# Local-attention transformer on one core: band mask as 64x32 tiles, scores in two halves of TensorE's queue, and new orders on every engine

## The diff under test

- The mask is written by eight matmuls of 64 rows by 32 columns of weights and 512 moving columns, one for each window and each of even and odd heads; `band16` holds a second copy of the band turned by 64 rows for the tiles whose queries lie in the other half.
- `scores(u)` becomes `scores(u, 0)` (mask and blocks 0 to 3) and `scores(u, 1)` (blocks 4 to 7), with the V0 projection and, in some steps, `transpose_x` between them.
- Every engine's `step` has a new order, with other lags: the FFN's up-projections 0, 0, 1, 1, 2 stand in the step of lag 8, and the first half of the exponentials moves to the step of the scores. PSUM banks of the chunks are dealt out anew, and the pipeline has one step fewer.
- Both copies of pT move from ScalarE to VectorE, the copies of v's second half and oT's second half from VectorE to ScalarE.

```diff
@@ -67,7 +67,7 @@
     k = np.array(WINDOW_START)[q // WIN] + np.arange(SPAN)[None, :]
     band = np.where((k <= q) & (q <= k + WIN), 0.0, MASKED).astype(np.float32)
     ident = np.eye(P, dtype=np.float32)
-    return (0.5 * rope).astype(np.float32), np.concatenate([band, ident], 1)
+    return (0.5 * rope).astype(np.float32), np.concatenate([band, ident, np.roll(band, P // 2, 0)], 1)
 
 
 def build(nc, x_d, ctx_d, xw_d, xv_d, bv_d, wqkv_d, qk_scale_d, wo_d, w1_d, w2_d, vec_d, rope_d, const_d, out_d):
...
@@ -88,10 +88,10 @@
     qks = sb("qks", [P, 2, E])
     rope_base = sb("rope_base", [P, 4, E])
     rope = sb("rope", [P, 2, 4, E])
-    consts = sb("consts", [P, SPAN + P])
+    consts = sb("consts", [P, SPAN + P + SPAN])
     ident = consts[:, SPAN:SPAN + P]
     ident16 = sb("ident16", [P, P], BF16)
-    band16 = sb("band16", [P, BLOCKS, SPAN], BF16)
+    band16 = sb("band16", [P, 2, BLOCKS, SPAN], BF16)
     zeros = sb("zeros", [P, B])
     half_shift = sb("half_shift", [P, 1])
     threes = sb("threes", [P, 2 * H])
...
@@ -141,13 +141,13 @@
 
     ps = nc.alloc_psum_tensor("ps", [P, 8, 512], F32)
 
-    QKV_BANK = [0, 1, 0, 1, 0, 1]
-    TQ_BANK = [4, 5, 5, 4]
-    TP_BANK = [5, 4]
-    GATE_BANK = [1, 0, 1]
-    VALUE_BANK = [0, 1, 0]
+    QKV_BANK = [0, 0, 1, 1, 0, 0]
+    TQ_BANK = [5, 4, 4, 5]
+    TP_BANK = [5, 5]
+    GATE_BANK = [1, 1, 1]
+    VALUE_BANK = [0, 0, 1]
     O_BANK = [6, 7]
-    Y_BANK, D_BANK, X_BANK, XH_BANK = 7, 7, 6, 5
+    Y_BANK, D_BANK, X_BANK, XH_BANK = 7, 6, 6, 4
     S_BANK = [2, 3]
 
     def sem(name):
...
@@ -190,7 +190,7 @@
 
 
 
-    FIRST_STEP, LAST_STEP = -7, 103
+    FIRST_STEP, LAST_STEP = -7, 102
 
     def live(s, lag):
         return 0 <= s - lag < UNITS
...
@@ -408,16 +410,20 @@
                     i = tr(ps[:, TQ_BANK[c], k * P:(k + 1) * P], t1[:, c, k * P:(k + 1) * P], ident)
                 i.then_inc(tq_ps[c], 1)
 
-            def scores(u):
-
-
-                for c in range(4):
-                    if c in (Q1, K1):
+            def scores(u, h2):
+
+
+                for c in (2 * h2, 2 * h2 + 1):
+                    if c in (Q0, Q1):
                         pe.wait_ge(tq_ready[c], u + 1)
-                for odd in range(2):
-                    mm(ps[:, S_BANK[odd], :], ident16[:], band16[:].rearrange("p c w -> p (c w)"), start=True, stop=False,
-                       skip_group_check=True)
-                for c in range(BLOCKS):
+
+                for g in range(P // WIN if h2 == 0 else 0):
+                    for odd in range(2):
+                        r, q = slice(E * odd, E * odd + E), slice(WIN * g, WIN * g + WIN)
+                        rows = slice(E * odd + WIN * (g % 2), E * odd + WIN * (g % 2) + WIN)
+                        mm(ps[q, S_BANK[odd], :], ident16[r, rows], band16[r, int(g // 2 != odd)].rearrange("p c w -> p (c w)"),
+                           start=True, stop=False, skip_group_check=True)
+                for c in range(4 * h2, 4 * h2 + 4):
                     for g in range(P // WIN):
                         for odd in range(2):
                             r, q = slice(E * odd, E * odd + E), slice(WIN * g, WIN * g + WIN)
...
@@ -494,85 +500,82 @@
                 i.then_inc(f_y_ps, 1)
 
             def step(s):
-                if due(s, 9):
-                    bank_free_of_quad(s, f_gate, 9, FCH, -2)
-                    ffn_up_gate((s - 9) // QUAD, 2)
-                if due(s, 9):
-                    bank_free_of_quad(s, f_gate, 9, FCH, -1)
-                    ffn_up_value((s - 9) // QUAD, 0)
+                if live(s, 0):
+                    bank_free(s, (v_ready[1], 2), (rope_done[Q0], 1))
+                    bank_free_of_quad(s, f_h, 9, FCH, -1)
+                    project(s - 0, K0)
                 if due(s, 9):
                     bank_free_of_quad(s, f_gate, 9, FCH)
-                    ffn_up_value((s - 9) // QUAD, 1)
+                    ffn_up_value((s - 9) // QUAD, 2)
+                if live(s, 3):
+                    bank_free(s, (pt_ready[0], 3), (tq_ready[Q0], 2))
+                    transpose_p(s - 3, 1)
+                if live(s, 1):
+                    bank_free_of_quad(s, f_xhT, 8, 1)
+                    transpose_qk(s - 1, K0)
                 if due(s, 9):
-                    bank_free_of_quad(s, f_h, 9, FCH, -2)
-                    ffn_up_value((s - 9) // QUAD, 2)
-                if due(s, 8):
-                    bank_free(s, (pt_ready[0], 3), (tq_ready[Q1], 2), (pt_ready[0], 4), (pt_ready[0], 5))
-                    ffn_transpose((s - 8) // QUAD)
-                if live(s, 0):
-                    bank_free(s, (rope_done[K1], 1))
-                    bank_free_of_quad(s, f_h, 9, FCH, -1)
-                    project(s - 0, K0)
+                    ffn_down((s - 9) // QUAD)
                 if live(s, 0):
                     bank_free(s, (rope_done[Q1], 1))
-                    bank_free_of_quad(s, f_h, 9, FCH)
+                    project(s - 0, K1)
+                if live(s, 1):
+                    bank_free(s, (pt_ready[1], 3), (tq_ready[Q0], 2))
+                    transpose_qk(s - 1, K1)
+                if live(s, 3):
+                    bank_free_of_quad(s, x_final, 9, 1, NQ)
+                    bank_free(s, (x_updated, 4))
+                    weigh_values(s - 3)
+                if live(s, 0):
+                    bank_free(s, (rope_done[K0], 0))
                     project(s - 0, Q0)
                 if live(s, 1):
-                    bank_free(s, (pt_ready[0], 3), (tq_ready[Q1], 2))
-                    bank_free_of_quad(s, f_xhT, 8, 1)
-                    transpose_qk(s - 1, K0)
+                    bank_free(s, (tq_ready[K1], 1))
+                    transpose_qk(s - 1, Q0)
+                if live(s, 0):
+                    bank_free(s, (rope_done[K1], 0))
+                    project(s - 0, Q1)
                 if live(s, 1):
-                    bank_free(s, (pt_ready[1], 3), (tq_ready[K1], 2))
-                    transpose_qk(s - 1, Q0)
-                if live(s, 3):
-                    bank_free_of_input(s, 10)
-                    bank_free(s, (x_updated, 4))
-                    weigh_values(s - 3)
+                    transpose_qk(s - 1, Q1)
                 if live(s, 1):
-                    bank_free(s, (rope_done[K0], 0), (rope_done[K1], 1))
-                    project(s - 1, V1)
+                    bank_free(s, (exp_ready[3], 2))
+                    scores(s - 1, 0)
                 if live(s, 1):
-                    bank_free(s, (tq_ready[Q0], 1))
-                    transpose_qk(s - 1, K1)
-                if live(s, 1):
-                    bank_free(s, (rope_done[Q0], 0), (rope_done[Q1], 1))
+                    bank_free(s, (rope_done[Q0], 0), (v_ready[1], 2))
                     project(s - 1, V0)
-                if live(s, 0):
-                    bank_free(s, (v_ready[1], 1), (rope_done[K0], 0))
-                    project(s - 0, K1)
-                if due(s, 9):
-                    bank_free(s, (o_ready[1], 3), (x_updated, 4), (x_updated, 5), (x_updated, 6))
-                    ffn_down((s - 9) // QUAD)
-                if live(s, 1):
-                    bank_free(s, (tq_ready[K0], 1))
-                    transpose_qk(s - 1, Q1)
-                if live(s, 0):
-                    bank_free(s, (v_ready[0], 1), (rope_done[Q0], 0))
-                    project(s - 0, Q1)
-                if live(s, 3):
-                    bank_free(s, (o_ready[1], 3))
-                    bank_free_of_quad(s, x_final, 9, 1, NQ)
-                    output_projection(s - 3)
-                if due(s, 8):
-                    bank_free(s, (rope_done[K1], 0), (v_ready[1], 1), (v_ready[1], 2), (v_ready[1], 3), (v_ready[1], 4), (v_ready[1], 5))
-                    ffn_up_gate((s - 8) // QUAD, 0)
                 if due(s, 9, -NQ, QUADS - NQ):
+                    bank_free(s, (o_ready[0], 3), (o_ready[0], 4), (o_ready[0], 5), (o_ready[0], 6))
                     bank_free_of_input(s, 13)
                     transpose_x((s - 9) // QUAD + NQ)
                 if live(s, 1):
-                    bank_free(s, (exp_ready[2], 2))
-                    bank_free(s, (exp_ready[3], 2))
-                    scores(s - 1)
+                    scores(s - 1, 1)
+                if live(s, 1):
+                    bank_free(s, (v_ready[0], 1), (rope_done[Q0], 0))
+                    project(s - 1, V1)
                 if due(s, 8):
-                    bank_free(s, (rope_done[Q1], 0), (v_ready[0], 1), (v_ready[0], 2), (v_ready[0], 3), (v_ready[0], 4), (v_ready[0], 5))
-                    ffn_up_gate((s - 8) // QUAD, 1)
+                    bank_free(s, (rope_done[Q1], 0), (rope_done[Q1], 1), (rope_done[Q1], 2), (rope_done[Q1], 3), (rope_done[Q1], 4), (rope_done[Q1], 5))
+                    ffn_up_gate((s - 8) // QUAD, 0)
                 if live(s, 2):
                     transpose_p(s - 2, 0)
-                if live(s, 2):
```

(165 more changed lines are left out.)

## The program it belongs to

```python
def local_attention(q, k, v):
    ...
    mask = (it < jb) | (it > jb + w) | (jb == -1)
    sim = jnp.einsum('bhwie,bhwje->bhwij', bq, bk2) * QK_SCALE
    sim = jnp.where(mask, -jnp.finfo(sim.dtype).max, sim)
    attn = jax.nn.softmax(sim, -1)
    out = jnp.einsum('bhwij,bhwje->bhwie', attn, bv2)
...
for i in range(DEPTH):
    x = attn_layer(shift_tokens(x), Wqkv[i], q_scale[i], k_scale[i], Wo[i]) + x
    x = ffn_layer(shift_tokens(x), ln_g[i], ln_b[i], W1[i], b1[i], W2[i], b2[i]) + x
```

## The kernel as it stood

| what | value |
|---|---|
| time, median of 3 runs (lowest, highest) | 1658.93 us (1653.15, 1659.83) |
| profiled execution: its own time, its span | 1655.81 us, 1654.0 us |
| TensorE busy | 1485.1 us (90%) |
| ScalarE, GpSimd, VectorE busy | 1314.5, 1279.5, 1223.0 us (79%, 77%, 74%) |
| granted TensorE clock, mean over the span | 0.979 |
| chain that ended last, by engine | PE 51%, ACT 32%, DVE 5%, POOL 5%, issue 5% |
| two mask matmuls a unit (x192), mean of one | 57.6 us busy, 381 ns |
| 128 score matmuls a unit (x12288), mean of one | 148.6 us busy, 226 ns |
| mean of one copy: pT and v on ScalarE, v and oT on VectorE | 596, 678, 666, 679 ns |

### Its profile

The page is one execution under the profiler, slowest core; times in us unless marked ns, Lnnn a source line. Parts: engine busy times, 40 slices in busy tenths (PEclk is TensorE's granted clock), DMA queues, the critical chain, the costliest instruction groups (busy, mean ns, idle before and its releaser), DMA issues.

```text
span 1654.0 us, 68231 instructions
## 1 busy us (share of the span) xinstructions
PE 1485.1 (90%) x28624; PEld 1207.0 (73%) x28624; DVE 1223.0 (74%) x2376; ACT 1314.5 (79%) x4789; POOL 1279.5 (77%) x1540
## 2 busy tenths in 40 slices
PE   6588999999899899999888999999999899999985
PEld 4467777787677688777777777777777777777874
DVE  6676886887687877768876777878688677777762
ACT  3387887987888888878878888888788797887883
POOL 4388787887787888877978878778779787887761
PEclk9699999999999999999999999999999999999998
DMA  4011220112121121212111212112122012111111
GB/s 128 10 48 52 60 56 27 48 49 58 53 62 28 49 58 46 67 35 55 41 42 47 70 41 56 47 30 66 45 66 56 22 41 60 39 41 47 29 47 33
DMA packets 51021, 80.70 MB, mean 49 GB/s; under 512 B 8962, under 2 KB 16948, under 8 KB 50716
## 3 DMA queue, kind: packets, MB, share of 16 engines
q1 hardware_dynamic: 50716, 76.34, 16.6%
HBM read 18.69 MB, written 1.05 MB: 12 GB/s over the span
## 4 chain that ended last, share of the span: by engine, by line
PE 51%; ACT 32%; DVE 5%; POOL 5%; issue 5%; DMA 0%; SPq 0%; DVEq 0%; POOLq 0%
ACT pr L659 13%; PE ps L424 8%; ACT sq L625 5%; PE ps L401 5%; PE ps L408 5%; PE ps L452 4%; PE ps L462 4%; PE ps L434 4%; PE ps L493 4%; PE ps L402 4%; PE ps L403 4%; ACT pT L665 3%; ACT kT L650 3%; PE ps L418 3%; ACT qT L650 3%
## 5 line engine op out<-in xcount | busy, mean ns | idle before, releaser
L799 POOL TENSOR_TENSOR t<-t 128x512 f32<-128x512 f32 x384 | 498.8, 1299 | 203.9 <-DVE t L984 203.8
L659 ACT ACTIVATE pr<-ps,nmax 128x64 f32<-128x64 f32 x1536 | 475.4, 362 | 1.2 <-DVE nmax L999 1.2
L820 POOL TENSOR_TENSOR t<-t,rn 128x512 f32<-128x512 f32 x384 | 392.7, 1044 | 7.5
L659 ACT ACTIVATION_READ_ACCUMULATOR pr<-ps,nmax 128x1 f32 x1536 | 381.1, 257 | 0.0
L982 DVE TENSOR_TENSOR t<-ps,rope 128x512 f32<-128x512 f32 x384 | 263.0, 685 | 144.9 <-PE ps L408 75.0
L625 ACT ACTIVATE sq<-ps 128x512 f32<-128x512 f32 x384 | 240.4, 646 | 60.6 <-PE ps L403 60.0
L401 PE MATMUL ps<-w_hi,xt_hi 128*128 128x512 f32 x576 | 270.7, 470 | 17.0 <-DVE t L984 5.5
L961 DVE TENSOR_REDUCE sums<-sq 128x8 f32<-128x512 f32 x384 | 249.7, 666 | 19.9 <-ACT sq L625 19.9
L984 DVE TENSOR_TENSOR t<-ps,rope 128x512 f32<-128x512 f32 x384 | 261.3, 680 | 0.0
L402 PE MATMUL ps<-w_lo,xt_hi 128*128 128x512 f32 x576 | 230.5, 400 | 1.4 <-issue 1.4
L403 PE MATMUL ps<-w_hi,xt_lo 128*128 128x512 f32 x576 | 231.1, 401 | 0.3 <-issue 0.3
(11 more groups left out here) (123 smaller groups left out, 2764.4 us busy)
## 6 DMA issues: line engine op xcount, KB each, us to landing
v_win<-v SPq DMA_DIRECT2D x384, 128.0 KB, 2.3
wqkv<-wqkv_in SPq DMA_DIRECT2D x36, 256.0 KB, 3.9
xsh<-xr SPq DMA_DIRECT2D x24, 224.0 KB
wo<-wo_in SPq DMA_DIRECT2D x6, 512.0 KB, 3.4
w<-w_in SPq DMA_DIRECT2D x6, 342.0 KB, 4.4
w<-w_in SPq DMA_DIRECT2D x6, 172.5 KB
x<-x_in SPq DMA_DIRECT2D x4, 256.0 KB, 5.9
out<-x SPq DMA_DIRECT2D x4, 256.0 KB, 2.7
```

What stands on the lines that cost most here:

```text
L659: i = A(pr[:, c, odd * SPAN:(odd + 1) * SPAN], ps[:, S_BANK[odd], c * SPAN:(c + 1) * SPAN], ACT.Exp, bias=nmax[:, odd, c:c + 1], accum_out ...
L799: G.tensor_tensor(t1[:, c, :], t1[:, c, :], t2[:, c, :], ALU.add).then_inc(qk_added[c], 1)
L820: G.tensor_tensor(w, w, rn[:, par(u), h2, a, :].unsqueeze(2).broadcast_to([P, 8, E]), ALU.mult).then_inc(done, 1)
```

## A guess before measuring

TensorE was taken to bound the kernel. The terms -19 (mask), -20 (copy wait), +10 (passage), -2 (last step) and +8 (new waits) summed to -23 us: 1636 us predicted, between 1602 and 1668 us.

## Timing with the edit

Faster: a run takes 4.5% less time than it did.

| | before | after |
|---|---|---|
| time, median | 1658.93 us | 1585.80 us (1583.05 to 1586.32) |
| ratio, 95% interval | 1 | 0.9549 (0.9522 to 0.9575) |
| TensorE busy; its idle time in the span | 1485.1; 168.9 us | 1466.0; 114.5 us |
| ScalarE, GpSimd, VectorE busy | 1314.5, 1279.5, 1223.0 us | 1328.7, 1277.8, 1209.8 us |
| chain that ended last | PE 51%, ACT 32%, DVE 5%, POOL 5% | PE 52%, POOL 37%, ACT 4%, DVE 3% |

The change took off 73 us where 23 us were forecast. The two busy sums say where to look: TensorE's work fell by 19 us and its idle time by 54 us.

The account below looks back on a forecast made before the run.

Parts of the forecast that it names:

- TensorE bounds the kernel, so what is worth time is its work or a wait in front of it: Whole step: TensorE is 92% busy from 124 to 1404 us, so only its work or waits before it are worth time.
- The mask, 0.2 us in 96 units, 19 us: Mask before the scores: eight tiles side by side take about 0.3 us instead of two full passes, saving 19 us.
- The rival that the tiles run one after another: Mask: eight tiles in series, 8 x 0.21 against 0.43 us, giving about 1775 us; slower endings together had chance 0.14.
- The wait for the copy, 20 us of 33.9: Before the mask: TensorE's wait for the last copy of the scores' operands shrinks, as the first half needs half the copies.
- One more passage, 10 us: From small tiles to a projection: first matmul holds its successor 0.33 instead of 0.23 us, costing 10 us in all.
- Copies traded between ScalarE and VectorE cancel: Two pT copies against one of v and one of oT, 0.6 to 0.7 us each: no net effect.
- One step fewer at the end, 2 us at most: End of the pipeline: the step removed is mostly empty, saving 2 us at most.
- New waits of 8 us from the FFN and from the copy of Q1 behind both copies of oT: New orders: waits in the step with five of six FFN projections and at Q1's copy, set at 8 us cost.

## Review

### Why the prediction was too small

**The main cause.** The split of the scores and the new orders took off most of it: with them and the old whole-array mask the kernel took 0.9607 of the time before, 65 us; the tiled mask added 10 to 14 us, to 0.9549 and 73 us. By an estimate, about half of the 65 us is the end of stalls in TensorE's supply of instructions. The kernel before has 42.7 us of idle time inside the scores that no engine ends, in 26 gaps of about 1.6 us, every one where one block of 256 instructions ends and the next begins; with three of the eight blocks of scores left out, no order changed and TensorE's work not less, it took 1628.07 us, 0.981 (0.975 to 0.987) of before, 32 us less, and the gaps were gone. After the change 6.0 us of them are left. The estimate carries these 32 us over to the changed kernel, which no run shows directly. The rest of the 65 us, some 33 us by difference, is the new orders together; which of them gives it is open.

**"TensorE bounds the kernel, so what is worth time is its work or a wait in front of it": held in its first half, failed in its second.** For the first half speaks that 66 us of ScalarE's work taken out of the kernel before gave 0.4% and out of the kernel after nothing, and that the end of the stalls alone gave 32 us. But a wait in front of TensorE's work was not worth its length, because another stood just behind it. Splitting the scores alone, around the output projection: 53 us of gaps and the 33.9 us wait for the copy of k gone, no change in time, since the first half then waited 62.3 us in front of the mask, mostly for its banks, and the cut cost TensorE 25 us of work. The copies of the last q and k put ahead of the last exponentials: the 33.9 us wait gone, 0.3% slower, with 33 us of waits for GpSimd in its place instead of 4.

**The mask, 0.2 us in 96 units, 19 us: mechanism right, size off both ways.** The eight 64x32 tiles do run side by side, and the scores start 0.30 us sooner (0.22 instead of 0.52 us behind the mask), 29 us in all. TensorE's busy time was lower by 25 us for it, but only 10 to 14 us reached the end. In the kernel before, the tiled mask alone was 0.7% slower (1677.59 us): its twelve more instructions lengthened the stalls by 22 us, and the clock fell 14 times instead of 5, so TensorE's work fell by 7 us only. The rival that the tiles run one after another, 1775 us, fell. The Trainium skill says the same of the tiles on its page "TensorEngine Tiling (Array Packing)", section Tiling Modes, where 64x32 is a configuration of eight tiles and different tiles work in parallel; the 0.22 us for eight passes of 512 columns agrees.

**The wait for the copy, 20 us of 33.9: failed as a gain.** It fell by 26 us, to 7.9 us, as the prediction said it would. But waits for GpSimd's product and VectorE's rotation rose from 7.4 to 40.9 us, so it was traded.

**The term that was missing: the stalls inside the scores.** The list of TensorE's waits had them as its longest row, 42.7 us, ahead of the 33.9 us that the prediction used. The sum puts them at nothing and gives no reason. With the gaps at the same place in other lines they are 53.4 us, of which 7.6 us are left after the change, and the clock that fell behind five of them is an estimated 8.5 us more. The prediction even had what makes them: scores 10 ns apart, so 256 instructions, weight loads counted, in 1.4 us, against 2.15 us at least from the start of a block's packet to its first instruction. This was the step that failed by the most.

**One more passage, 10 us: right.** The first matmuls of the projections take 282.9 us of busy time instead of 270.7. It is not so everywhere: the cut around the output projection in the kernel before cost 25 us.

**Copies traded between ScalarE and VectorE cancel: right.** ScalarE's busy time rose by 14 us and VectorE's fell by 13 us, of 1300 and 1200.

**One step fewer at the end, 2 us at most: not seen.** From the start of the last unit's mask to the end of the span it took 54.8 us after the change and 49.3 us before (1580.5 - 1525.7 and 1654.0 - 1604.7).

**New waits of 8 us from the FFN and from the copy of Q1 behind both copies of oT: wrong in place.** The wait of the scores for q is 7.9 us in all, and that of the FFN's value projections for the gate 1.6 us. The new order hangs on V0's projection between the halves: with the halves adjacent and it behind them, the kernel took 1719.59 us, 134 us more than after; with it ahead of them 1641.34 us. Most of that is waits for copies and banks (71.1 and 57.0 us, and 88.9 us), not stalls of instructions (14.0 and 19.0 us).

### What to carry to other kernels

Read the rows called "issue" when an engine runs hundreds of small instructions in a row, and look where they fall: inside an unbroken run, at every 256th instruction, they were stalls of the supply; in front of a first instruction the same word stood for a wait for banks. Put long instructions between such runs, or make the run shorter; here the first gained time only together with new orders on the other engines. Where five in-order queues are tuned against each other, the longest wait is no measure of what its removal brings: three single edits that took 34 to 87 us of work or waits off an engine gave between +0.3 and -0.4%, while the joint order gave some 2% beyond the stalls, by difference. A shorter pass on the busiest engine can cost time if it lengthens a run of small instructions. And count the records of a group against its weight loads before an idle time in front of it is believed: in three of the traces one missing matmul a unit passed for 12 to 15 us of waiting.

### What the runs showed of the hardware

- TensorE's instructions arrive in packets of 16 KB, 256 of them each (227 packets for 58,251 instructions, 231 for 59,086). A block was entered 2.15 us after its packet's start at the earliest. How long the block ahead took does not decide: those ahead of the 26 gaps in the scores took 4.2 to 9.8 us, and of six that took under 3 us only two ended in a gap. What counts is how much of it is left when the packet starts: 0.4 to 1.6 us in 25 of the 26, with gaps of 1.6 us on average (42.7 us in 26). The Trainium skill, "Runtime: NRT & Kernel Launch", section Instruction fetch mechanics, has the same blocks of 256 instructions in 16 KiB, fetched by the sequencer's own DMA queue, and calls the cost of crossing one mostly hidden. Here 187 of 227 packets came without a gap, which agrees, and the other 40 cost 53.4 us of 1654 us; in the scores the measurement decides.
- Behind a stall of 1.5 to 1.9 us TensorE's granted clock fell to 1.2 GHz for 3.4 us in five of 26 cases; with stalls of 1.8 to 3.7 us (the tiled mask alone) it did so more often, 14 times. In the kernels with the split alone and with three blocks of scores left out, which have no such stalls in their scores, it never did from 100 us to the last scores, though waits of up to 1.7 and 2.3 us for banks and for a copy stand in front of them.
- Of the kernels on one chip, the one without the stalls also spread less: 1663.54 to 1666.27 us in 10 runs with the split alone, 1656.41 to 1682.09 us in 19 runs of the kernel before. That the stalls make the spread is only argued.
- A change from small tiles to whole-array work costs about 0.1 us: 0.33 instead of 0.23 us behind the first matmul.
